# Y sums by accumulating DMA, eps on GpSimd, new order tables, in a fused attention, Mamba and mixture-of-experts layer

## The chip, the cores and the metric

The kernel runs on one core of one Trainium2 chip. The metric is the device time of one execution in microseconds. The engines are TensorE (PE; its weight loads are listed as PEld), VectorE (DVE), ScalarE (ACT), GpSimd (POOL) and SyncE (SP). Each runs its own instructions in a fixed order and waits on semaphores for the others.

## What is computed

Eight items (the batch) go through one layer. The numbers are F = 64, H = 4, L = 256, D = 256; 128 text tokens are put behind each item's 256, so T = 384 tokens.

```
tok:    q, k, v = projections of x           # per item
        y = sigmoid(q) * (ew @ (exp(k) * v)) / (ew @ exp(k))
        h = layernorm(y @ out_w + out_b + x)
h = concat([h, txt])                         # 384 tokens
attn:   xn = layernorm(h);  x_in, z = split(xn @ W_in)
        xc = silu(conv4(x_in));  dt, Bm, Cm = split(xc @ W_x)
        delta = softplus(dt @ W_dt + b_dt)
        for s in 16 states:                  # a scan over the tokens
            state[s] = state[s] * exp(delta * A[s]) + delta * xc * Bm[s]
        y = sum over s of state[s] * Cm[s]  +  xc * D
        h = h + layernorm(xn + (y * silu(z)) @ W_out)
ffn:    z = layernorm(h)
        two loops: zn = rmsnorm(z); 2 of 4 groups of 2 experts are weighted
                   z = z + sum over 8 experts of weight * (silu(zn @ w1) @ w2)
        h = h + z
```

Every layer norm divides by the root of the variance plus eps.

## The kernel before

Tokens, or the 512 inner channels as 4 blocks of 128, lie on the 128 partitions. All weights stay in SBUF. The work of an item is cut into stages, and each engine has a written list of stages in the order in which it runs them: START for the beginning, then PERIOD, repeated for the items (lines 51 to 198; `order()`, line 202, unrolls them). A "+" or "-" behind a stage means an item later or earlier. In the repeated part three items are in work at once: the attention of one (tok stages), the Mamba scan of the one before (widen, conv, delta, cast, db, scan, c_times, sum, finish, mamba_out), and the experts of the one before that (up, silu, down, add). Nothing but these lists and the semaphores sets the order.

The scan. For each of the 16 states s: TensorE spreads a row of Bm over the partitions (cast, line 510), VectorE multiplies it with delta * xc (db, line 847) and scans (scan, line 857), in two halves of 768 columns, since the product lies in two banks of PSUM. ScalarE makes the decay exp(delta * A) (line 660). The state goes into one of three buffers ST (RING = 3). Then GpSimd multiplies it with a row of Cm (c_times, line 1030; SP has loaded the row, spread over the partitions, line 398) and adds it to Y (sum, line 1040), both over 128x1536 float32. scan.s waits until sum.s-3 is done (line 856). State 15 is multiplied and added on VectorE (finish, lines 866 and 868), which waits for sum.14 and then multiplies with silu(z) (line 870); mamba_out on TensorE (line 518) waits for that. tap and abs of the next item also wait for the sums, as CONV and EX lie in the buffers of ST.

The layer norms. VectorE makes mean and variance (bn_stats, bn_aggr) and adds eps to the variance in an operation of its own: VE1 (line 751) and VE2 (line 769) in tok_stats and tok_norm, VE3 (line 879) and VE4 (lines 893 and 894) in out_stats and out_norm, SSE (line 897, stage ms) for the rms norm of loop 1 of the experts. GpSimd raises the result to the power -0.5 (pow1 to pow4, pow_z; lines 1017, 1020, 1043, 1046, 1050). VectorE then uses it in tok_norm (line 763), tok_x2 (line 773), out_norm, zn and z.

The chain between mix_out and turn_x2.0 on TensorE is: tok_stats (VectorE), pow1 (GpSimd), tok_norm (VectorE), pow2 (GpSimd), tok_x2 (VectorE). Between loop 0 and loop 1 of the experts: the last adds (VectorE), square (ScalarE), ms (VectorE), pow_z (GpSimd), zn.1 (VectorE), turn_z.1 (TensorE), high.1 (ScalarE, line 665), low.1 (VectorE, line 917), up.8.0 (TensorE).

At the beginning w1 is loaded twice, its largest value is found (w1_max, w1_top on VectorE, then a reduction over the partitions on GpSimd, line 1056), a scale is made from it (w1_scale), and w1 is split into two float16 parts (w1_split on ScalarE, w1_low on GpSimd, line 1060).

Of the kernel before, what the change touches and what calls it, by code (L numbers as in the profile page):

```python
# [13 lines left out]
P = 128  # L14
# [49 lines left out]
        cast.1 widen_z.3 cast.2 project.0+ cast.3 cast.4 cast.5 project.1+ cast.6 project.2+ project.3+ cast.7  # L64
        mix.0+ mix.1+ cast.8 turn_mixed+ mix_out+ cast.9 cast.10 cast.11 cast.12 turn_x2.0+ cast.13 turn_x2.1+
        cast.14 cast.15 widen_x.0+ widen_x.1+ widen_x.2+ widen_x.3+ mamba_out.0 mamba_out.1 mamba_out.2 dbc+
        delta.0+ delta.1+ delta.2+ turn_z.0.0 turn_z.0.1 turn_z.0.2 delta.3+ widen_z.0+ up.0.0 logits.0 cast.0+
        up.0.1 up.1.0 down.0.0 up.1.1 down.0.1 up.2.0 down.0.2 widen_z.1+ down.1.0 up.2.1 widen_z.2+ up.3.0
        widen_z.3+ down.1.1 down.1.2 cast.1+ down.2.0 up.3.1 down.2.1 down.2.2 up.4.0 cast.2+ down.3.0 down.3.1
        up.4.1 cast.3+ down.3.2 project.0++ up.5.0 cast.4+ up.5.1 down.4.0 up.6.0 down.4.1 down.4.2 cast.5+  # L70
        project.1++ down.5.0 down.5.1 up.6.1 down.5.2 up.7.0 project.2++ cast.6+ down.6.0 up.7.1 down.6.1
        project.3++ cast.7+ down.6.2 down.7.0 mix.0++ cast.8+ down.7.1 down.7.2 mix.1++ turn_mixed++ turn_z.1.0
        turn_z.1.1 turn_z.1.2 cast.9+ mix_out++ up.8.0 logits.1 up.8.1 cast.10+ up.9.0 down.8.0 up.9.1 down.8.1
        down.8.2 up.10.0 down.9.0 up.10.1 turn_x2.0++ up.11.0 cast.11+ turn_x2.1++ down.9.1 down.9.2 cast.12+
        down.10.0 up.11.1 cast.13+ up.12.0 down.10.1 down.10.2 cast.14+ down.11.0 down.11.1 up.12.1 down.11.2
# [34 lines left out]
        scan.9.1 db.10.0 scan.10.0 db.10.1 scan.10.1 db.11.0 tok_norm+ scan.11.0 db.11.1 scan.11.1 db.12.0  # L110
        scan.12.0 tok_x2+ db.12.1 scan.12.1 db.13.0 scan.13.0 db.13.1 scan.13.1 db.14.0 scan.14.0 db.14.1
        scan.14.1 db.15.0 scan.15.0 db.15.1 scan.15.1 conv.0+ conv.1+ conv.2+ finish.0 finish.1 conv.3+
        out_stats.0 out_stats.1 out_stats.2 out_norm bc+ xb.0+ z zn.0.0 zn.0.1 zn.0.2 xb.1+ xb.2+ low.0 xb.3+
        ope+ shift.0 del+ db.0.0+ weigh.0 add.0.0 add.0.1 add.0.2 add.1.0 scan.0.0+ db.0.1+ scan.0.1+ add.1.1
        add.1.2 db.1.0+ scan.1.0+ db.1.1+ scan.1.1+ add.2.0 add.2.1 db.2.0+ scan.2.0+ add.2.2 add.3.0 db.2.1+
# [1014 lines left out]
```

## Time and profile before

| | us |
|---|---|
| median of 3 runs | 1886.95 (1885.29 to 1888.73) |
| the profiled execution | 1886.55 |
| its span | 1884.7 |
| busy: PE, PEld | 1581.5 (84%), 1122.7 (60%) |
| busy: DVE, ACT, POOL | 1386.7 (74%), 1006.1 (53%), 907.5 (48%) |
| Y sums on POOL (line 1040) | 412.7 in 120 operations |
| products with C on POOL (line 1030) | 413.3 in 120 operations |

A busy share is a mean over the whole span. The span has a beginning without expert work (to about 260 us), seven stretches that are nearly alike, and an end in which only experts are left (from about 1711 us). Each is to be read for itself.

### The profile page before, as it was taken

What the parts mean: (1) busy time and instruction counts of PE and PEld (TensorE: products, weight loads), DVE (VectorE), ACT (ScalarE), POOL (GpSimd) and SP (SyncE); (2) the same over time, 40 slices, a digit from 0 to 9 for tenths busy, and PEclk for the clock granted to TensorE, in tenths of its full rate; (3) what the DMA queues carried; (4) which work ended last, traced back from release to release, by engine and by line L of the source; (5) the groups of instructions that cost most, each with busy time, mean ns of one, the idle gap of its engine ahead of it and who ended that gap; (6) DMA issues with size and microseconds to landing.
All of it is one profiled execution on the core that took longest, in us unless ns stands there. A gap on an engine that the chain in (4) does not pass through costs nothing. (4 is left out here: it accounts for less than half of the span.)

```text
span 1884.7 us, 21962 instructions
## 1 busy us (share of the span) xinstructions
PE 1581.5 (84%) x7792; PEld 1122.7 (60%) x7792; DVE 1386.7 (74%) x2137; ACT 1006.1 (53%) x1613; POOL 907.5 (48%) x309
## 2 busy tenths in 40 slices
PE   4533289889988999889988999889997899799989
PEld 2212157656665666656665666656665666567766
DVE  4497968987689867997689867997689867884121
ACT  0672259643875367643875367643874367542221
POOL 0478707770286507770286507771286507870000
PEclk8665689989998999999998999999998999899999
DMA  8201000100000000100000000000000000000000
GB/s 302 66 21 27 17 10 22 30 17 10 18 26 22 13 19 21 30 18 10 18 26 22 13 18 22 27 20 10 18 23 18 14 18 21 23 17 9 1 1 9
DMA packets 28424, 49.30 MB, mean 26 GB/s; under 512 B 3722, under 2 KB 24716, under 8 KB 28060
## 3 DMA queue, kind: packets, MB, share of 16 engines
q1 hardware_dynamic: 28316, 47.91, 8.3%
q8 instruction: 62, 1.02, 0.2%
q14 instruction: 46, 0.38, 0.1%
HBM read 44.36 MB, written 3.54 MB: 25 GB/s over the span
## 5 line engine op out<-in xcount | busy, mean ns | idle before, releaser
L418 PE MATMUL YP<-W,HH 128*128 128x256 f32 x3072 | 709.9, 380 | 3.9 <-DVE Z L981 3.9
L1030 POOL TENSOR_TENSOR ST<-ST,CB 128x1536 f32<-128x1536 f32 x120 | 413.3, 3445 | 472.1 <-DVE ST L857 472.0
L418 PEld LDWEIGHTS YP<-W,HH 128*128 128x128 f32 x3072 | 576.0, 190 | 104.8 <-ACT HH L678 12.7
L418 PE MATMUL HP<-ZNT,W 128*128 128x384 f16 x3072 | 556.1, 333 | 24.8 <-ACT HH L678 18.9
L857 DVE TENSOR_TENSOR_SCAN ST<-DA,MP 128x768 f32<-128x768 f32 x256 | 448.6, 1752 | 23.8 <-ACT DA L660 4.1
L678 ACT ACTIVATE HH<-HP,UNSCALE 128x384 f32<-128x384 f32 x512 | 283.4, 579 | 326.0 <-PE HP L418 221.8
L418 PEld LDWEIGHTS HP<-ZNT,W 128*128 128x128 f16 x3072 | 301.5, 100 | 241.9 <-ACT HH L678 32.7
L1040 POOL TENSOR_TENSOR U<-U,ST 128x1536 f32<-128x1536 f32 x120 | 412.7, 3439 | 9.4
L660 ACT ACTIVATE DA<-DEL,CHAN 128x383 f32<-128x383 f32 x512 | 271.8, 602 | 95.6 <-DVE ST L857 94.9
L847 DVE TENSOR_TENSOR MP<-DU,MP 128x768 f32<-128x768 f32 x256 | 245.7, 960 | 93.8 <-PE MP L418 80.4
L981 DVE SCALAR_TENSOR_TENSOR Z<-YP,COMB,Z 128x256 f32<-128x256 f32 x384 | 166.0, 476 | 142.4 <-PE YP L418 140.0
L678 ACT ACT_TABLE_LOAD x92 | 118.0, 1283 | 39.0 <-PE YP L418 37.8
L418 PE MATMUL MP<-X2T,WIN 128*128 128x384 f32 x256 | 102.9, 534 | 27.9 <-DVE ST L786 13.4
L418 PE MATMUL MP<-BC,PICK 128*128 128x384 bf16 x128 | 46.8, 366 | 81.0 <-DVE MP L847 80.3
L613 ACT ACTIVATE ST<-MP,CHAN 128x384 f32<-128x384 f32 x32 | 21.5, 671 | 129.4 <-PE MP L418 125.1
L418 PEld LDWEIGHTS MP<-X2T,WIN 128*128 128x128 f32 x256 | 50.3, 206 | 62.6 <-issue 30.8
L1043 POOL TENSOR_TENSOR RSTD<-VE,HALF 128x3 f32<-128x3 f32 x8 | 6.9, 862 | 149.9 <-DVE VE L879 149.9
L418 PEld LDWEIGHTS MP<-BC,PICK 128*128 128x128 bf16 x128 | 13.2, 103 | 109.0 <-DVE MP L847 103.7
L660 ACT ACT_TABLE_LOAD x59 | 75.7, 1283 | 1.1
L786 DVE SCALAR_TENSOR_TENSOR ST<-MP,CHAN,ST 128x383 f32<-128x383 f32 (+2 forms) x96 | 58.7, 614 | 14.5 <-ACT ST L613 12.2
L467 PE MATMUL MP<-IDENT,EK 128*128 128x128 f32 x48 | 11.6, 369 | 50.6 <-DVE EK L773 49.7
L518 PE MATMUL MP<-WOUT,SZ 128*128 128x256 f32 x192 | 47.4, 391 | 7.2 <-DVE SZ L870 7.2
(153 smaller groups left out, 1262.1 us busy)
## 6 DMA issues: line engine op xcount, KB each, us to landing
CB<-rows_c SPq DMA_DIRECT2D x128, 192.0 KB, 3.0
HH<-in_w SPq DMA_DIRECT2D x16, 512.0 KB, 4.5
W<-in_w SPq DMA_DIRECT2D x1, 4096.0 KB, 17.4
out_h<-Z SPq DMA_DIRECT2D x8, 384.0 KB, 2.6
X<-in_x SPq DMA_DIRECT2D x8, 256.0 KB, 3.7
WIN<-in_w_in SPq DMA_DIRECT2D x1, 1024.0 KB
H<-in_txt SPq DMA_DIRECT2D x8, 128.0 KB, 2.0
ROW<-in_rows SPq DMA_DIRECT2D x1, 512.0 KB
```

The costliest lines, as they stand in the source:

```text
L418: return nc.tensor.matmul(out_, lhsT, rhs, start=(k == 0), stop=(k == n - 1))
L467: mm = nc.tensor.transpose(MP[:, 3, tb * P:(tb + 1) * P], X2[:, tb, kb * P:(kb + 1) * P], IDENT[:, :])
L518: nc.tensor.matmul(mamba_out(tb), SZ[:, m, own], WOUT[:, m, :], start=(m == 0), stop=False)
L613: a.activation(CONV[:, m, :], MP[:, WIDE[m], 0:T], ACT.Identity, bias=CHAN[:, m, C_CONVB:C_CONVB + 1], scale=CHAN[:, m, TAPS - 1:TAPS]).th ...
L660: ins = a.activation(DA[:, n % DAS, m, 1:], DEL[:, m, 1:], ACT.Exp, scale=CHAN[:, m, C_A + s:C_A + s + 1])
L678: a.activation(HH[:, n % 2, fb, :], HP[:, fb % 2, 0:T], ACT.Silu, scale=UNSCALE[:, 0:1]).then_inc(silued, 1)
L786: ins = v.scalar_tensor_tensor(out=CONV[:, m, j:], in0=xin[:, 0:T - j], scalar=CHAN[:, m, TAPS - 1 - j:TAPS - j], in1=CONV[:, m, j:], op0= ...
L847: v.tensor_tensor(DB.rearrange("p (m t) -> p m t", m=HM), DU[:, own, :], MP[:, 2, 0:T].unsqueeze(1).to_broadcast([P, HM, T]), ALU.mult).th ...
L857: v.tensor_tensor_scan(wide(ST[:, s % RING, own, :]), wide(DA[:, n % DAS, own, :]), DB, 0.0, ALU.mult, ALU.add).then_inc(scanned, 1)
L981: v.scalar_tensor_tensor(out=z[:, tb, :], in0=y_out(c), scalar=COMB[:, n // E, tb, n % E:n % E + 1], in1=z[:, tb, :], op0=ALU.mult, op1=AL ...
L1030: g.tensor_tensor(ST[:, s % RING], ST[:, s % RING], CB[:, n % CBS, :].unsqueeze(1).to_broadcast([P, M, T]), ALU.mult).then_inc(hc_made, 1)
L1040: g.tensor_tensor(Y[:, :, :], Y[:, :, :], ST[:, s % RING], ALU.add).then_inc(y_summed, 1)
```

## The change

Each Y sum is no longer a GpSimd addition but a DMA from SBUF to SBUF that GpSimd issues and that adds its source to its destination. Its semaphore y_summed counts 16 for each DMA, so all waits on it are multiplied by 16. GpSimd issues a sum after waiting for the c_times of the same state and for the landing of the sum before.

The additions of eps move from VectorE into pow1 to pow4 and pow_z on GpSimd, against a tile EPS that is filled at the start (for VE4's first half and for SSE as a multiplication and addition with constants). The stage ms is gone. bn_aggr signals var1 to var4 itself.

All five order tables are new.

```diff
 RSTD1 and VE1, pow1 (pow2 and pow3 alike with VE2, VE3):
-                    pool.wait_ge(var1, i + 1)
+                    pool.wait_ge(var1, LB * (i + 1))
+                    g.tensor_tensor(VE1[:, :], MV_T[:, 0:LB, 1], EPS[:, 0:LB], ALU.add).then_inc(eps1, 1)
+                    pool.wait_ge(eps1, i + 1)
                     g.tensor_tensor(RSTD1[:, :], VE1[:, :], HALF[:, 0:LB], ALU.pow).then_inc(rstd1, 1)
 sum:
                     if s:
-                        pool.wait_ge(y_summed, n)
+                        pool.wait_ge(y_summed, 16 * n)
                     else:
                         pool.wait_ge(y_started, M * (i + 1))
-                    g.tensor_tensor(Y[:, :, :], Y[:, :, :], ST[:, s % RING], ALU.add).then_inc(y_summed, 1)
+                    g.dma_start(Y[:, :, :], ST[:, s % RING], accum_op=ALU.add).then_inc(y_summed, 16)
 pow_z:
-                    pool.wait_ge(ms_made, i + 1)
+                    pool.wait_ge(squared, TB * (i + 1))
+                    g.tensor_scalar(SSE[:, :], SS[:, :], 1.0 / D, RMS_EPS, ALU.mult, ALU.add).then_inc(rms_from, 1)
+                    pool.wait_ge(rms_from, i + 1)
                     g.tensor_tensor(RMS[:, :], SSE[:, :], HALF[:, 0:TB], ALU.pow).then_inc(rms_made, 1)
 VectorE:
-                    v.tensor_scalar(VE1[:, :], MV_T[:, 0:LB, 1], LN_EPS, None, ALU.add).then_inc(var1, 1)
-                    v.tensor_scalar(VE2[:, :], MV_T[:, LB:, 1], LN_EPS, None, ALU.add).then_inc(var2, 1)
-                elif stage == "ms":
-                    v.tensor_scalar(SSE[:, :], SS[:, :], 1.0 / D, RMS_EPS, ALU.mult, ALU.add).then_inc(ms_made, 1)
                     if half == 0 and s >= RING:
-                        dve.wait_ge(y_summed, (S - 1) * i + s - RING + 1)
+                        dve.wait_ge(y_summed, 16 * ((S - 1) * i + s - RING + 1))
...
```

The parts of the repeated tables that the prediction speaks of, old and new:

```diff
 TensorE
-        mix.0 cast.8- down.7.1-- down.7.2-- mix.1 turn_mixed turn_z.1.0--
-        turn_z.1.1-- turn_z.1.2-- cast.9- mix_out up.8.0-- logits.1-- up.8.1-- cast.10- up.9.0-- down.8.0--
-        up.9.1-- down.8.1-- down.8.2-- up.10.0-- down.9.0-- up.10.1-- turn_x2.0 up.11.0-- cast.11- turn_x2.1
-        down.9.1-- down.9.2-- cast.12- down.10.0-- up.11.1-- cast.13- up.12.0-- down.10.1-- down.10.2-- cast.14-
-        down.11.0-- down.11.1-- up.12.1-- down.11.2-- up.13.0-- cast.15- up.13.1-- down.12.0-- up.14.0--
-        widen_x.0 widen_x.1 down.12.1-- widen_x.2 down.12.2-- down.13.0-- up.14.1-- mamba_out.0- 
+        mix.0 down.6.1-- down.6.2-- mix.1
+        cast.8- down.7.0-- down.7.1-- turn_mixed down.7.2-- mix_out turn_z.1.0-- turn_z.1.1-- turn_z.1.2--
+        cast.9- up.8.0-- logits.1-- up.8.1-- up.9.0-- down.8.0-- cast.10- up.9.1-- down.8.1-- turn_x2.0
+        down.8.2-- up.10.0-- down.9.0-- up.10.1-- turn_x2.1 down.9.1-- cast.11- down.9.2-- up.11.0-- down.10.0--
+        down.10.1-- cast.12- up.11.1-- down.10.2-- up.12.0-- cast.13- down.11.0-- up.12.1-- down.11.1-- cast.14-
+        down.11.2-- up.13.0-- down.12.0-- up.13.1-- cast.15- down.12.1-- down.12.2-- up.14.0-- widen_x.0
+        widen_x.1 down.13.0-- widen_x.2 up.14.1-- down.13.1-- mamba_out.0-
 VectorE
-        db.8.0- add.7.1-- add.7.2-- scan.8.0- ms-- tok_y.1 zn.1.0-- zn.1.1-- zn.1.2-- db.8.1- scan.8.1- db.9.0-
-        low.1-- scan.9.0- tok_stats db.9.1- shift.1-- scan.9.1- tok_norm db.10.0- scan.10.0- weigh.1-- add.8.0--
-        add.8.1-- tok_x2 db.10.1- add.8.2-- add.9.0-- scan.10.1-
+        db.7.1- tok_y.0 add.6.0-- add.6.1-- scan.7.1- tok_y.1 add.6.2-- add.7.0-- db.8.0- scan.8.0- add.7.1--
+        add.7.2-- db.8.1- zn.1.0-- zn.1.1-- zn.1.2-- scan.8.1- low.1-- tok_stats db.9.0- scan.9.0- tok_norm
+        shift.1-- db.9.1- scan.9.1- tok_x2 weigh.1-- add.8.0-- add.8.1-- add.8.2-- db.10.0- scan.10.0-
 GpSimd
-        c_times.7- sum.7- pow_z-- h2-- c_times.8- sum.8- pow1 c_times.9- sum.9- pow2 beta c_times.10- sum.10-
+        c_times.6- sum.6- c_times.7- sum.7- pow_z-- h2-- c_times.8- sum.8- pow1 pow2 c_times.9- sum.9- beta
```

And of the tables of the beginning: on GpSimd `w1_scale pow1 pow2 beta w1_low.0 ...` becomes `pow1 pow2 beta w1_scale w1_low.0 ...`, with w1_low.6 and w1_low.7 behind c_times.3 and c_times.4; on VectorE `w1_top tok_stats tok_norm w1_scale tok_x2 conv.0` becomes `tok_stats tok_norm w1_max.7 tok_x2 w1_top w1_scale conv.0`; on ScalarE w1_split.0 stands behind tap.1 instead of ahead of x2t.0, and the last two splits behind decay.5 and decay.6. On SP, x_load and txt_load change places and two loads of w1 and one of C move by a few places.

## Rows read from the trace of the kernel before

**Rows 1.** Windows: start:end, length; busy PE, PEld, DVE, ACT, POOL; clock, DMA share, GB/s.
```profile
100.00:240.00 140.00, 47.48 (x117) 26.02 (x116) 118.74 (x115) 51.08 (x95) 105.81 (x33) 0.57 0.08 22
...
650.00:870.00 220.00, 199.39 (x1021) 144.29 (x1020) 175.88 (x276) 126.19 (x202) 112.20 (x38) 0.98 0.07 19
```

**Rows 2.** Waits of TensorE, 650 to 865 us: us in total, times, longest.
```profile
PE MP L418 <- DVE MP L847: 4.4, 5, 2.4
```

**Rows 3.** Timeline 770 to 815 us: start, duration, instruction, [idle before <- what ended it].
```profile
775.78 1.27 DVE L897 TENSOR_SCALAR SSE<-SS 128x3 f32<-128x3 f32 x1
...
779.75 1.08 PE L447 MATMUL MP<-IDENT,SG 128*128 128x128 f32 x4 [5.10 <-DVE SG L743]
...
780.63 1.49 PE L531 MATMUL HP<-IDENT,ZN 128*128 128x128 f32 x6
...
784.10 0.95 DVE L917 TENSOR_TENSOR ZNT<-HP,ZNT 128x768 f16<-128x768 f32 x1
...
788.02 2.16 DVE L751 TENSOR_SCALAR VE<-MV_T 128x2 f32<-128x2 f32 x1
...
794.31 3.43 POOL L1030 TENSOR_TENSOR ST<-ST,CB 128x1536 f32<-128x1536 f32 x1 [3.34 <-DVE ST L857]
794.46 7.14 DVE L763 SCALAR_TENSOR_TENSOR H<-H,RSTD,ROW 128x256 f32<-128x256 f32 x2
...
810.46 1.05 DVE L773 TENSOR_SCALAR EK<-H,MV_T,RSTD 128x256 f32<-128x256 f32 x3
...
811.56 0.86 PE L467 MATMUL MP<-IDENT,EK 128*128 128x128 f32 x3 [4.64 <-DVE EK L773]
```

**Rows 4.** One line of the kernel, 763: duration in ns, smallest/median/largest.
```profile
L763 DVE SCALAR_TENSOR_TENSOR H<-H,RSTD,ROW x16: 469/3566/3668, 49.6 to 1436.3; 128x256 f32<-128x256 f32 x16
```

**Rows 5.** Groups by line and shape: busy us, mean ns | idle before, releaser.
```profile
L868 DVE TENSOR_TENSOR U<-U,ST 128x768 f32<-128x768 f32 x16 | 15.3, 958 | 0.5
...
L447 PE MATMUL MP<-IDENT,SG 128*128 128x128 f32 x32 | 8.2, 408 | 37.7 <-DVE SG L743 37.7
...
L1020 POOL TENSOR_TENSOR RSTD<-VE,HALF 128x3 f32<-128x3 f32 x8 | 6.9, 863 | 15.0 <-DVE VE L769 15.0
```

**Rows 6.** Chain that ended last: start, us; one up (12 matmuls) and one down (8).
```profile
1676.98 1.95 PE HP L418 x12
1678.93 1.73 PE YP L418 x8
```

**Rows 7.** DMA issues: count, KB each, median us from issue to landing.
```profile
HH<-in_w SPq DMA_DIRECT2D x16, 512.0 KB, 4.5
W<-in_w SPq DMA_DIRECT2D x1, 4096.0 KB, 17.4
out_h<-Z SPq DMA_DIRECT2D x8, 384.0 KB, 2.6
...
H<-in_txt SPq DMA_DIRECT2D x8, 128.0 KB, 2.0
```

**Rows 8.** Timeline of the first scan: first c_times, last scan, sum.14.
```profile
107.54 3.44 POOL L1030 TENSOR_TENSOR ST<-ST,CB 128x1536 f32<-128x1536 f32 x1 [15.69 <-DVE ST L857]
...
218.09 1.75 DVE L857 TENSOR_TENSOR_SCAN ST<-DA,MP 128x768 f32<-128x768 f32 x1
...
219.68 3.43 POOL L1040 TENSOR_TENSOR U<-U,ST 128x1536 f32<-128x1536 f32 x1
```

**Rows 9.** Timeline of the beginning: pow1 behind the reduction, and conv.0.
```profile
48.79 0.73 POOL L1017 TENSOR_TENSOR RSTD<-VE,HALF 128x2 f32<-128x2 f32 x1 [8.57 <-issue]
...
62.30 1.92 DVE L786 SCALAR_TENSOR_TENSOR ST<-MP,CHAN,ST 128x383 f32<-128x383 f32 x3 [7.89 <-ACT ST L613]
```

**Rows 10.** Timelines of TensorE and GpSimd: cast.11, sum.14, mamba_out.0 of one item.
```profile
815.58 0.33 PE L418 MATMUL MP<-BC,PICK 128*128 128x384 bf16 x1
...
846.12 3.43 POOL L1040 TENSOR_TENSOR U<-U,ST 128x1536 f32<-128x1536 f32 x1
...
861.09 1.89 PE L518 MATMUL MP<-WOUT,SZ 128*128 128x256 f32 x8
```

More of the change, by code:

```diff
@@ L71 @@
[L71 to L75, printed above, removed]
@@ new lines @@
+        up.7.1 mix.0++ down.6.1 down.6.2 mix.1++ cast.8+ down.7.0 down.7.1 turn_mixed++ down.7.2 mix_out++
+        turn_z.1.0 turn_z.1.1 turn_z.1.2 cast.9+ up.8.0 logits.1 up.8.1 up.9.0 down.8.0 cast.10+ up.9.1 down.8.1
+        turn_x2.0++ down.8.2 up.10.0 down.9.0 up.10.1 turn_x2.1++ down.9.1 cast.11+ down.9.2 up.11.0 down.10.0
+        down.10.1 cast.12+ up.11.1 down.10.2 up.12.0 cast.13+ down.11.0 up.12.1 down.11.1 cast.14+ down.11.2
+        up.13.0 down.12.0 up.13.1 cast.15+ down.12.1 down.12.2 up.14.0 widen_x.0++ widen_x.1++ down.13.0
@@ L110 @@
[L110 to L114, printed above, removed]
@@ L120 @@
-        zn.1.2 db.8.1+ scan.8.1+ db.9.0+ low.1 scan.9.0+ tok_stats++ db.9.1+ shift.1 scan.9.1+ tok_norm++
-        db.10.0+ scan.10.0+ weigh.1 add.8.0 add.8.1 tok_x2++ db.10.1+ add.8.2 add.9.0 scan.10.1+ db.11.0+
-        scan.11.0+ db.11.1+ scan.11.1+ add.9.1 add.9.2 db.12.0+ scan.12.0+ db.12.1+ scan.12.1+ db.13.0+
-        scan.13.0+ db.13.1+ scan.13.1+ add.10.0 add.10.1 db.14.0+ scan.14.0+ add.10.2 add.11.0 db.14.1+
-        scan.14.1+ add.11.1 add.11.2 db.15.0+ scan.15.0+ db.15.1+ scan.15.1+ finish.0+ conv.0++ add.12.0
@@ new lines @@
+        add.5.1 add.5.2 db.6.1+ scan.6.1+ db.7.0+ tok_kv.3++ scan.7.0+ db.7.1+ tok_y.0++ add.6.0 add.6.1
+        scan.7.1+ tok_y.1++ add.6.2 add.7.0 db.8.0+ scan.8.0+ add.7.1 add.7.2 db.8.1+ zn.1.0 zn.1.1 zn.1.2
+        scan.8.1+ low.1 tok_stats++ db.9.0+ scan.9.0+ tok_norm++ shift.1 db.9.1+ scan.9.1+ tok_x2++ weigh.1
+        add.8.0 add.8.1 add.8.2 db.10.0+ scan.10.0+ add.9.0 db.10.1+ scan.10.1+ add.9.1 add.9.2 db.11.0+
+        scan.11.0+ db.11.1+ scan.11.1+ add.10.0 add.10.1 db.12.0+ scan.12.0+ db.12.1+ scan.12.1+ db.13.0+
@@ new lines @@
+        add.10.2 add.11.0 scan.13.0+ db.13.1+ scan.13.1+ add.11.1 add.11.2 db.14.0+ scan.14.0+ db.14.1+
+        scan.14.1+ db.15.0+ add.12.0 add.12.1 scan.15.0+ db.15.1+ scan.15.1+ conv.0++ finish.0+ finish.1+
+        conv.1++ conv.2++ out_stats.0+ out_stats.1+ add.12.2 add.13.0 out_stats.2+ out_norm+ conv.3++ zn.0.0+
+        zn.0.1+ zn.0.2+ z+ add.13.1 add.13.2 low.0+ bc++ xb.0++ add.14.0 xb.1++ xb.2++ add.14.1 xb.3++ add.14.2
+        add.15.0 ope++ add.15.1 add.15.2 del++ shift.0+ weigh.0+ add.0.0+ add.0.1+ add.0.2+ add.1.0+ db.0.0++
@@ L140 @@
+        c_times.12 c_times.13 sum.12 c_times.14 sum.13 sum.14 pow3 pow4 c_times.0+ sum.0+ c_times.1+ sum.1+
+        c_times.2+ sum.2+ c_times.3+ sum.3+ c_times.4+ sum.4+ c_times.5+ sum.5+ c_times.6+ sum.6+ c_times.7+
+        sum.7+ pow_z h2 c_times.8+ sum.8+ pow1++ pow2++ c_times.9+ sum.9+ beta++ c_times.10+ sum.10+ c_times.11+
+        sum.11+ c_times.12+ sum.12+ c_times.13+ sum.13+ c_times.14+ sum.14+ pow3+ pow4+ c_times.0++
     """,
@@ new lines @@
+        add.11.1-- add.11.2-- db.14.0- scan.14.0- db.14.1- scan.14.1- db.15.0- add.12.0-- add.12.1-- scan.15.0-
+        db.15.1- scan.15.1- conv.0 finish.0- finish.1- conv.1 conv.2 out_stats.0- out_stats.1- add.12.2--
+        add.13.0-- out_stats.2- out_norm- conv.3 zn.0.0- zn.0.1- zn.0.2- z- add.13.1-- add.13.2-- low.0- bc xb.0
+        add.14.0-- xb.1 xb.2 add.14.1-- xb.3 add.14.2-- add.15.0-- ope add.15.1-- add.15.2-- del shift.0-
+        weigh.0- add.0.0- add.0.1- add.0.2- add.1.0- db.0.0 scan.0.0 db.0.1 scan.0.1
```

224 lines of the change are left out of this document (109 added, 115 removed).

## The prediction

> **What bounds the kernel now.** I read the table of windows first, then TensorE's waits in one steady stretch, then the stretch of time in which the longest of them fall, and last the two places without cover: the first scan and the end of each scan.
>
> In the steady part TensorE is busy for 199 of 220 us and GpSimd for 112, so the Y sums that leave GpSimd free no engine that sets the pace there. From 100 to 240 us it is the other way round: TensorE 47, GpSimd 106, VectorE 119 of 140 [rows 1]. So the change is worth something in three places: TensorE's waits in the steady part, the first scan, and whatever the longer or shorter chain of sums does to the end of a scan.
>
> TensorE's largest steady waits are 5.1 us at turn_mixed, 4.6 us at turn_x2 [rows 3] and 4.4 us in five casts [rows 2]. The first two come from VectorE. mix.1 is followed directly by turn_mixed, so the whole of tok_y.1 is waited for. In the chain behind mix_out stand an addition of eps to a 128x2 tile of 2.16 us and two normalizing operations of 7.14 us together, which began 0.15 us after a c_times on GpSimd [rows 3]; the same operation took 0.47 us at its shortest [rows 4]. VectorE is held up there by GpSimd.
>
> **The change, part by part.** Times are against the profiled execution, 1886.55 us with a span of 1884.7; the median of the runs is 1886.95, the same for this purpose.
>
> *The eps additions.* Six small VectorE operations per item go (VE1, VE2, VE3, two of VE4, SSE); GpSimd gets the same six, in front of its five pows. VectorE loses 2.16 us for VE1 and 1.27 us for SSE where GpSimd was in the way [rows 3]. On GpSimd no tensor_scalar is shown; the nearest are the pows on tiles of the same size, 0.86 us [rows 5]; bounds nothing and the 3.43 us of a whole Y sum [rows 8]. I take 0.86 for each. They lie on the chains mix_out to turn_x2 and loop 0 to loop 1 of the experts, so both get 0.7 to 0.9 us per pow in exchange.
>
> *The tables in the steady part.* New between mix.1 and turn_mixed: a cast and two downs, 2 x 1.73 us [rows 6], and 0.2 more, with the ms of 1.27 gone from VectorE: the 5.1 us go. Between mix_out and turn_x2.0 the cover falls from six ups and four downs to four and two, that is by 2 x 1.95 + 2 x 1.73 = 7.4 us [rows 6], partly replaced by the turn_z that now stand there. The chain shortens by more: GpSimd now waits at pow2 directly behind pow1 instead of running c_times.9 and sum.9 in between, so the two normalizing operations should take 0.94 instead of 7.14, VE1's 2.16 go, and tok_x2 is put ahead of weigh.1 and of the first adds, about 5 us more (L763 ended at 801.6, the statistics behind it took some 1.2, yet L773 began at 810.46 [rows 3]); 1.6 us of eps come in. So the 4.6 us go too. A new wait comes: mix_out no longer stands between turn_z.1 and up.8.0, so TensorE waits for high.1 and low.1, from the turn's end at 782.12 to low.1's at 785.05 [rows 3], less 0.3 us of cover, 2.6 us. Sum 5.1 + 4.6 - 2.6 = 7.1; I take 6.0, as cast.10 will wait about 1 us for db.9.1, which now stands behind tok_norm and shift.1. This holds for items 2 to 7: TensorE's idle time before turn_mixed is 37.7 us in all [rows 5], six times 5.1 and 7 us for the two items of the beginning. 6 x 6.0 = 36 us.
>
> *A Y sum as a DMA.* 120 GpSimd additions of 3.43 us [rows 8] become 120 accumulating DMAs of 768 KB. GpSimd issues sum.s only when sum.s-1 has landed; behind that wait stand c_times.s+1 and, at their places, pow1, pow2, pow_z and h2, and scan.s+3 waits for the landing. One sum per landing: call this the turn. Before, it was c_times plus sum, 6.9 us where nothing else held it. Now c_times runs under the DMA, so the turn is issue, transfer and hand-over. Not shown by the trace. Lower bound: a store of half the size, 2.6 us; upper: a load of 512 KB, 4.5 us, three times for two reads and a write of 768 KB, 13.5 us [rows 7]. In between, for two reads (1536 KB): the line through the stores and small loads (128 KB 2.0, 384 KB 2.6) gives 2.6 + 1152 x 0.6/256 = 5.3; the line through the loads (512 KB 4.5, 4096 KB 17.4) gives 4.5 + 1024 x 12.9/3584 = 8.2. The sum reads SBUF as the store does and writes it as the loads do; I take the middle, 6.8, and 0.2 for the hand-over: 7.0 us.
>
> The row of the 512 KB load shows 4.5 us [rows 7]. The Trainium skill (DMA: Bandwidth & Descriptors, "Anatomy of one DMA") puts a DMA that GpSimd issues at 2.0 us plus its bytes at 436 GB/s; for 512 KB that is 3.2 us, so the loads of this trace, which SP issues, are slower than the rule. An estimate by it, with both operands read as the skill says of an addition in a DMA (Collectives: The Full Stack, "The bandwidth ceiling"), is 5.6 us for a sum; the total would then be that of the first rival.
>
> *The first scan.* From the first c_times at 107.54 to the end of sum.14 at 223.11 [rows 8] it lasts 115.6 us, 3.44 and 15 turns of 7.47. A turn of 7.0 takes off 7 us, of which I count 5, since VectorE's own last scan ends only at 219.84 [rows 8]. The start itself: pow1 no longer stands behind the reduction over partitions, which held GpSimd for 8.57 us up to 48.79 [rows 9]. But VectorE's w1_scale, which waits for that reduction, now stands directly ahead of conv.0, and GpSimd begins it only behind beta, by my estimate near 54: 54 + 8.6 + 1.5 for w1_scale itself, 64 against conv.0's 62.30 [rows 9], so +2. Moving two w1_splits and w1_lows into the scan costs nothing: ACT and GpSimd have room there. Together -3.
>
> *The end of a scan.* From cast.11 to mamba_out.0 the new table holds 12 downs, 8 ups, 5 casts and 3 widens, 41 us by the prices of [rows 6] (a widen 1.3, a cast 0.2), against 39.5 in the old, where it took 45.5 [rows 10]. The chain beside it: scan.10.1's end, c_times 3.45, five turns, and 4.8 for finish (six operations of 0.96 [rows 5] less the one ahead of the wait). Before, sum.14 ended at 849.55 [rows 10], 34.6 us after the first c_times of that run, and finish, broken up by conv and adds, was over before mamba_out began at 861.09, 46.2 us after it. At 7.0 the chain is 3.45 + 35 + 4.8 = 43.2, with scan.10.1 up to 3 us later against cast.11 than before. A wash; every us of turn above costs 5 us in seven items, 35 us, and 15 in the first scan.
>
> *The rest*: the memset of EPS, SP's two swaps, the waits counted in sixteens: under 0.1 us each, before any work or beside it. The c_loads share the DMA engines with the sums; that is in the turn's price.
>
> Sum: 1886.55 - 36 - 3 = 1847.55, so **1848 us**.
>
> **The rivals.**
> *A short turn* (5.5 us: the store's line and the hand-over). For it: the sum reads SBUF as the store does. Against: every load's row. The end stretch loses the cast waits, 4 of 4.4 us [rows 2] in seven items, 28 us: 1820.
> *A long turn*, the other side. Its place is sum.10 to sum.14 and the first scan, its price 50 us per us of turn above 7 or so. -36 + 35 x (T - 7) + 15 x (T - 7.47) + 2 is zero at T = 7.8: from there the kernel is slower. At 8.5, the loads' line and a hand-over, 1886.55 - 36 + 52.5 + 15.5 + 2 = 1920. Above about 9 the whole scan no longer fits between cast.0 and mamba_out and each us costs 15 per item: at the bound of 13.5 beyond 2400. For it: loads in this trace stay far below the store's rate.
> *The waits only move.* TensorE, VectorE and GpSimd run fixed orders; if pow1 sits behind sum.8's wait, or low.1 behind scan.8.1, the 36 us come back elsewhere: 1886.55 - 3 = 1884. For it: three engines hand over in the same 30 us. Against: the chain shrinks by more than its cover.
>
> **How the numbers follow.** Forecast (turn 6.2 to 7.7, 1820 to 1880): 0.42. Short turn: 0.19. Long turn: 0.29. Waits only move: 0.10, of which 0.06 no change, 0.03 faster, 0.01 slower. No change means within 0.2%, 3.8 us, about what measurement can tell. Faster 0.42 + 0.19 + 0.03 = 0.64, same 0.06, slower 0.30. The range goes from 1812, a short turn with 8 us more from VectorE, to 1930, a turn of 8.7; beyond lie about 0.2, nearly all above. The likeliest case's own range is 1820 to 1880.
>
> **What would show it.** In the changed profile: the issues of successive sums on GpSimd 7 us apart in the first scan, where they follow each other; the operation of L763 at 0.5 us; no wait of 5 us at turn_mixed or turn_x2, 2 to 3 us at up.8.0; TensorE's waits on casts and mamba_out unchanged. Sums spaced 8 us or more, with TensorE waiting for finish or casts, would make it wrong; so would waits for GpSimd's rstd longer than now.

## The result and the profile after

The changed kernel takes 1776.3 us (median of four runs, 1774.6 to 1777.1) against 1887.8 us, a ratio of 0.941 with a 95% interval of 0.9394 to 0.9426. The direction was forecast; the gain of 110 us on the 1886.55 of the prediction is nearly three times the forecast 39, and the time lies below the stated range.

First the page of the changed kernel: busy time of the engines, then the group of the Y sums (line, operation | busy us, mean ns | idle before), then the sums' DMAs (KB, us from issue to landing).

```profile
PE 1558.6 (88%) x7792; PEld 1110.3 (63%) x7792; DVE 1342.1 (76%) x2090; ACT 1084.5 (61%) x1673; POOL 612.7 (35%) x357
...
L1035 POOL DMA_DIRECT2D U<-ST x120 | 106.6, 888 | 112.0 <-DMA U<-ST 93.5
...
U<-ST POOLq DMA_DIRECT2D x120, 768.0 KB, 6.4
```

A sum is 6.4 us from issue to landing; its issue takes 0.89 us of GpSimd's time. GpSimd is busy for 295 us less, VectorE for 45 us less. The six small operations per item that VectorE lost had taken 29.7 us of that (24.2 of it VE1 and SSE, held up); the rest, in balance, is in operations that it still runs.

The first scan, as GpSimd issues the sums (answers to [rows 8]):

```profile
107.85 3.44 POOL L1025 TENSOR_TENSOR ST<-ST,CB 128x1536 f32<-128x1536 f32 x1 [15.69 <-DVE ST L854]
111.61 1.17 POOL L1035 DMA_DIRECT2D U<-ST  x1 [0.32 <-POOL ST L1025]
...
118.77 0.89 POOL L1035 DMA_DIRECT2D U<-ST  x1 [1.63 <-DMA U<-ST]
...
211.37 0.87 POOL L1035 DMA_DIRECT2D U<-ST  x1 [1.81 <-DMA U<-ST]
217.67 0.86 POOL L1035 DMA_DIRECT2D U<-ST  x1 [5.42 <-DMA U<-ST]
```

The last sum is issued at 217.67 and lands near 224; before, the last addition ended at 223.11. Of the 14 spacings between issues eight are 6.3 to 7.2 us and six 7.6 to 10.0, the mean is 7.6. Before, the mean was 7.8, and sums that followed each other directly were 6.9 apart. The chain of sums by itself has gained nothing. But finish.0 starts 3.9 us earlier (224.09 instead of 227.95): on VectorE it stands behind conv, which waits for ScalarE's tap, and tap starts at 217.22, released by the landing of sum.13, instead of 221.07, released by TensorE.

The windows that answer to [rows 1], and one steady period, from one item's first finish operation to the next one's; then the same period of the kernel before:

```profile
100.00:240.00 140.00, 52.74 (x135) 29.71 (x135) 117.30 (x117) 55.94 (x101) 72.98 (x37) 0.59 0.51 106
650.00:870.00 220.00, 211.93 (x1118) 153.53 (x1117) 184.08 (x301) 161.49 (x244) 75.23 (x44) 1.00 0.35 74
609.49:805.40 195.91, 186.80 (x976) 135.43 (x975) 166.04 (x259) 138.32 (x210) 74.45 (x43) 1.00 0.39 82
```

```profile
636.18:848.26 212.08, 191.50 (x975) 137.77 (x974) 171.98 (x265) 125.49 (x200) 111.30 (x38) 0.98 0.07 20
```

The period falls from 212.1 to 195.9 us. TensorE is busy 4.7 us less for the same work (its granted clock is 1.00 instead of 0.98, so it spends nearly no time at the lower of its two levels) and idle 11.5 us less. By these marks the 110 us are 3.9 up to the first finish, 6.2 in the period behind it, 101.5 in the six others, and -1.4 at the end.

What TensorE still waits for in that period of the changed kernel (us in total, times, longest):

```profile
PE HP L416 <- DVE ZNT L908: 1.9, 1, 1.9
PE MP L516 <- DVE SZ L867: 1.8, 1, 1.8
PE MP L465 <- DVE EK L770: 1.7, 1, 1.7
PE MP L416 <- DVE MP L844: 1.5, 2, 1.3
PE HP L416 <- ACT HH L676: 1.0, 2, 0.6
```

The wait of 5.1 us at turn_mixed and the one for conv are gone; turn_x2's has shrunk from 4.6 to 1.7 [rows 3], the casts' from 4.4 [rows 2] to 1.5, and the new one at up.8.0 (line 908, low.1) is 1.9. The timeline of VectorE and GpSimd that answers to [rows 3]:

```profile
746.13 0.48 POOL L1008 TENSOR_TENSOR VE<-MV_T,EPS 128x2 f32<-128x2 f32 x1
...
747.44 0.88 DVE L761 SCALAR_TENSOR_TENSOR H<-H,RSTD,ROW 128x256 f32<-128x256 f32 x2
...
749.53 0.19 POOL L1013 TENSOR_TENSOR VE<-MV_T,EPS 128x3 f32<-128x3 f32 x1 [2.13 <-DVE MV_T L712]
...
752.82 4.15 DVE L770 TENSOR_SCALAR EK<-H,MV_T,RSTD 128x256 f32<-128x256 f32 x3
...
752.99 3.52 POOL L1025 TENSOR_TENSOR ST<-ST,CB 128x1536 f32<-128x1536 f32 x1 [2.33 <-DVE ST L854]
...
757.46 2.17 DVE L933 TENSOR_TENSOR PR<-PR,SM 128x12 f32<-128x12 f32 x1
757.46 2.13 POOL L1018 TENSOR_TENSOR H<-H,ROW 128x768 f32<-128x768 f32 x1
```

The two normalizing operations take 0.88 instead of 7.14 us. But tok_x2, 1.05 before, now takes 4.15, beside a c_times that began 0.17 us later, and a tiny operation of weigh.1 takes 2.17, as long as beta on GpSimd beside it. The hold-up by GpSimd is smaller, and stands elsewhere.

### The profile page after: what moved, and what is told of

Same layout as the page of the kernel before. It is cut to its first block and busy times, and to the rows that moved or that the text cites. A ratio compares the mean times of both kernels' runs of the same rounds, so it can differ in the third digit from the quotient of the medians.

```text
span 1774.6 us, 22039 instructions
## 1 busy us (share of the span) xinstructions
PE 1558.6 (88%) x7792; PEld 1110.3 (63%) x7792; DVE 1342.1 (76%) x2090; ACT 1084.5 (61%) x1673; POOL 612.7 (35%) x357
## 5 line engine op out<-in xcount | busy, mean ns | idle before, releaser
L658 ACT ACTIVATE DA<-DEL,CHAN 128x383 f32<-128x383 f32 x512 | 270.4, 602 | 55.8 <-DVE ST L854 54.9
L1035 POOL DMA_DIRECT2D U<-ST x120 | 106.6, 888 | 112.0 <-DMA U<-ST 93.5
L416 PE MATMUL MP<-X2T,WIN 128*128 128x384 f32 x256 | 105.4, 545 | 22.1 <-DVE MP L844 9.2
L516 PE MATMUL MP<-WOUT,SZ 128*128 128x256 f32 x192 | 50.8, 411 | 22.1 <-DVE SZ L867 20.8
L516 PEld LDWEIGHTS MP<-WOUT,SZ 128*128 128x128 f32 x192 | 37.3, 205 | 31.1 <-DVE SZ L867 24.2
```

The source lines that it names most:

```text
L416: return nc.tensor.matmul(out_, lhsT, rhs, start=(k == 0), stop=(k == n - 1))
L516: nc.tensor.matmul(mamba_out(tb), SZ[:, m, own], WOUT[:, m, :], start=(m == 0), stop=False)
L658: ins = a.activation(DA[:, n % DAS, m, 1:], DEL[:, m, 1:], ACT.Exp, scale=CHAN[:, m, C_A + s:C_A + s + 1])
L1035: g.dma_start(Y[:, :, :], ST[:, s % RING], accum_op=ALU.add).then_inc(y_summed, 16)
```

## The experiments

The change has three parts: tables (T), sums as DMAs (S), eps on GpSimd (E). Each line gives the median, the ratio to the kernel before with its interval, and the mean of the five steady periods from the second finish to the seventh.

```
kernel             us       ratio  95%             period
before             1887                            212.4
T                  1811.1   0.959  0.9574-0.9607   201.2
S                  1861.7   0.986  0.9833-0.9881   209.2
E                  1865.8   0.988  0.9866-0.9893   208.4
S+E                1864.6   0.988  0.9852-0.9908   209.7
T+E                1813.2   0.960  0.9583-0.9618   201.3
T+S                1790.2   0.949  0.9479-0.9507   197.9
T+S+E (changed)    1776.3   0.941  0.9394-0.9426   195.6
```

**The tables alone** (sums and eps as before; ms put back ahead of zn.1).

> The five new order tables alone: the Y sums stay GpSimd additions, the eps additions stay on VectorE (the stage ms is put back ahead of zn.1). Theory A, the order does it: TensorE's waits at turn_mixed (5.1 us) and turn_x2 (4.6 us) are gone without any help from the sums, and most of the 110 us with them: 1785 to 1805 us, a steady period of 197 to 201 us against 212 before and 195 after. Theory B, the sums do it: with GpSimd still adding (3.4 us per state) VectorE's small operations are held up as before, pow1 sits behind a whole sum.8, and the waits come back at turn_x2 and up.8.0: 1830 to 1850 us, a period of 205 or more.

1811.1 us, 76 of the 110, between the two theories. TensorE's waits in one period:

```profile
PE MP L463 <- DVE EK L769: 5.1, 1, 5.1
PE HP L414 <- DVE ZNT L913: 1.9, 1, 1.9
PE MP L414 <- DVE MP L843: 1.9, 3, 1.1
```

turn_mixed's wait is gone, the casts' and ScalarE's are halved or less, but turn_x2's is not 4.6 but 5.1. Why, VectorE and GpSimd show:

```profile
769.73 7.32 DVE L769 TENSOR_SCALAR EK<-H,MV_T,RSTD 128x256 f32<-128x256 f32 x3
769.89 3.51 POOL L1026 TENSOR_TENSOR ST<-ST,CB 128x1536 f32<-128x1536 f32 x1 [2.63 <-DVE ST L853]
773.48 3.42 POOL L1036 TENSOR_TENSOR U<-U,ST 128x1536 f32<-128x1536 f32 x1
```

tok_x2 starts 0.16 us ahead of c_times.9 and ends when sum.9 does. At this place the new order only moved the hold-up from tok_norm to tok_x2.

**The sums alone, with eps, and the tables with eps.**

```diff
-g.tensor_tensor(Y[:, :, :], Y[:, :, :], ST[:, s % RING], ALU.add).then_inc(y_summed, 1)
+g.dma_start(Y[:, :, :], ST[:, s % RING], accum_op=ALU.add).then_inc(y_summed, 16)   # waits x 16
```

> Only the Y sums become accumulating DMAs; order tables and eps as before. Theory A: the waits of 5.1 us at turn_mixed and 4.6 us at turn_x2 come from the order and stay; a turn of 6.4 instead of 6.9 us takes 5 us off the first scan and little else: 1870 to 1885 us. Theory B: VectorE is held up less, its busy time falls by 30 us or more, the two normalizing operations take under 2 us together instead of 7.1, the wait at turn_x2 falls below 2 us: 1825 to 1850 us.

> Sums as DMAs and eps on GpSimd in the old order tables (the stage ms is taken out of VectorE's). Theory A: the old order keeps the waits; 1860 to 1880 us, at most 10 us below the sums alone. Theory B: the chains through VectorE are shorter by what GpSimd held up, so 1815 to 1840 us. A third theory, C, that the eps additions matter by themselves: 20 us or more below the sums alone.

> The new tables and eps on GpSimd, but the Y sums back as GpSimd additions: what the sums as DMAs are worth in the new order. Theory A: 1780 to 1800 us, 5 to 20 us above the changed kernel's 1776. Theory B: 1825 us or more, 50 us above it. The turn of the first scan goes back to 6.9 us or more (spacing of the sums) under both, which is 8 us of it.

S is worth 25.5 us in the old order, between the two theories; on T it is worth 21 (1811.1 to 1790.2), on T+E 37 (1813.2 to 1776.3), again between the two theories. S+E came as theory A has it. Of the 25.5, 6 come up to the first finish (227.95 to 221.99; the last sum is issued at 214.45 there). The rest goes with VectorE: its busy time falls by 55.8 us (1386.7 to 1330.9) with the same 2137 instructions. Groups of the kernel before, then of S (busy us, mean ns | idle before): the same operations, the same order.

```profile
L763 DVE SCALAR_TENSOR_TENSOR H<-H,RSTD,ROW 128x256 f32<-128x256 f32 x16 | 44.6, 2829 | 2.8 <-POOL RSTD L1017 2.8
...
L751 DVE TENSOR_SCALAR VE<-MV_T 128x2 f32<-128x2 f32 x8 | 13.3, 1666 | 0.3
L897 DVE TENSOR_SCALAR SSE<-SS 128x3 f32<-128x3 f32 x8 | 10.9, 1368 | 0.6 <-ACT ZN L684 0.6
```

```profile
L763 DVE SCALAR_TENSOR_TENSOR H<-H,RSTD,ROW 128x256 f32<-128x256 f32 x16 | 25.5, 1630 | 1.8 <-POOL RSTD L1017 1.8
...
L751 DVE TENSOR_SCALAR VE<-MV_T 128x2 f32<-128x2 f32 x8 | 1.3, 169 | 0.3
L897 DVE TENSOR_SCALAR SSE<-SS 128x3 f32<-128x3 f32 x8 | 1.1, 143 | 0.6 <-ACT ZN L684 0.6
```

With the sums gone from GpSimd, ms and VE1 take 0.14 and 0.17 us instead of 1.37 and 1.67. The Trainium skill (SBUF — State Buffer, "Who interferes with whom") says that the two engines share one pair of ports to SBUF, that a tensor_scalar of VectorE can take it whole, and that whoever issues first holds the other up. The traces agree in the lengths: tok_x2 takes 1.05 us by itself, 4.15 beside one GpSimd operation, 7.32 beside two. Its three operations one by one (ns, smallest/median/largest), in the changed kernel and in T:

```profile
L770 DVE TENSOR_SCALAR EK<-H,MV_T,RSTD x3: 390/401/3527, 752.8 to 756.6; 128x256 f32<-128x256 f32 x3
L769 DVE TENSOR_SCALAR EK<-H,MV_T,RSTD x3: 389/3521/3576, 769.7 to 773.5; 128x256 f32<-128x256 f32 x3
```

For each GpSimd operation of 3.4 to 3.5 us beside it, one of the three takes just as long, and the others keep their 0.4 us.

**Eps alone, and the change without it.**

> The kernel before with the eps additions on GpSimd and nothing else (the stage ms is taken out of VectorE's table). Theory 1, in the old order GpSimd's sums and c_times stand ahead of every pow, so VectorE's additions were hidden: 1883 to 1892 us. Theory 2, VectorE's additions of 1.3 to 2.2 us (ms, VE1) lie on TensorE's path: 1870 to 1880 us.

> The changed kernel with the eps additions back on VectorE: new tables and sums as DMAs, the stage ms ahead of zn.1. By the two pairs measured (tables alone 1811.1, with eps 1813.2; sums alone 1861.7, with eps 1864.6) eps on GpSimd is worth nothing or costs 2 to 3 us: 1771 to 1779 us. The rival, that with the sums gone the chain through VectorE is the one that sets the time and the additions of 1.8 to 2.2 us count: 1785 us or more, with TensorE's waits at up.8.0 and turn_x2 longer by 1 to 2 us each.

E alone is worth 23 us, so the reading of the pairs T, T+E and S, S+E as "worth nothing" was wrong; for the change without E the rival came true. E takes ms and VE1 off VectorE; S makes the same two short; hence S+E gains no more than either. With the old order the three end close together (208.4 to 209.7 us a period) and all still wait 3.9 to 4.0 us at turn_mixed; that this is one common limit is likely, not shown. In S the wait that left turn_x2 (4.6 to 0.7) is found partly at conv (1.8 to 3.2). In T, pow1 stands behind a sum.8 of 3.4 us, which hides VE1 (1.80 us there), and E is worth nothing; in T+S no sum stands there, VE1 is held up by c_times.8 (1.81 us), and E is worth 14. The waits are not those that the rival names: without E the waits at up.8.0 are no longer (9.5 us in 1100 against 9.6) and those at turn_x2 by 0.4 us a period. Of the 11.3 us in the five periods TensorE's busy time makes 9.3 (946.0 against 936.7, granted clock 0.99 against 1.00).

**tok_x2 ahead of scan.9.1**, in the changed kernel and in T.

```diff
-db.9.1- scan.9.1- tok_x2 weigh.1--
+db.9.1- tok_x2 scan.9.1- weigh.1--
```

> The changed kernel with tok_x2 moved ahead of scan.9.1 on VectorE. In the changed kernel tok_x2 begins 0.17 us ahead of c_times.9 and its three operations take 4.15 us. Theory 1, GpSimd's operation holds up VectorE's: tok_x2 now runs before c_times.9 can start, takes 1.4 us or less, ends 4 us earlier, the wait of 1.7 us at turn_x2 goes: 1762 to 1770 us. Theory 2, the three operations are slow by themselves or the block only moves to the next operations of the chain: no change, 1773 to 1780 us.

> New tables alone (sums and eps as before, 1811.1 us) with tok_x2 ahead of scan.9.1. There tok_x2 takes 7.32 us beside c_times.9 and sum.9, and TensorE waits 5.1 us at turn_x2. Theory 1, what the sums as DMAs are worth in the steady part is this one held-up operation: tok_x2 takes 1.4 us, the wait goes and with it the lower clock behind it: 1765 to 1780 us, a period of 193 to 196 us, so the sums need not move at all. Theory 2, GpSimd's 3.4 us per sum hold up VectorE wherever they fall: the wait comes back at the expert adds, casts or mamba_out, 1795 to 1811 us.

1779.8 us (0.9421 to 0.9449) and 1809.0 us (0.9575 to 0.9603): no gain against the changed kernel and against T, theory 2 in both. tok_x2 is short now and the wait at turn_x2 is gone, but the next operation beside c_times.9 is held up instead:

```profile
946.85 1.05 DVE L770 TENSOR_SCALAR EK<-H,MV_T,RSTD 128x256 f32<-128x256 f32 x3
...
949.64 3.44 POOL L1025 TENSOR_TENSOR ST<-ST,CB 128x1536 f32<-128x1536 f32 x1 [3.10 <-DVE ST L854]
...
950.02 3.08 DVE L933 TENSOR_TENSOR PR<-PR,SM 128x12 f32<-128x12 f32 x1
```

and TensorE waits for a cast (2.3 us) or, in T, for the adds (3.4 us).

**turn_x2.0 two places earlier, and one later.**

```diff
-cast.10- up.9.1-- down.8.1-- turn_x2.0 down.8.2-- up.10.0--
+cast.10- turn_x2.0 up.9.1-- down.8.1-- down.8.2-- up.10.0--   (early_turn)
+cast.10- up.9.1-- down.8.1-- down.8.2-- turn_x2.0 up.10.0--   (late_turn; cast.11 behind down.9.2)
```

> The changed kernel with turn_x2.0 moved ahead of up.9.1 and down.8.1 on TensorE: nothing that TensorE waits for comes earlier, so its wait at turn_x2 grows from 1.7 us by the cover taken away, 1.9 + 1.7 us, to about 5.3 us. It is a test of the clock term. Theory 1, a wait of 5 us costs its own length only: 3.6 us in 6.4 periods, 1799 us, TensorE's busy time per period stays at 187 us and the granted clock at 1.00. Theory 2, behind such a wait the granted clock falls for some us, and the matmuls behind it take longer: busy time per period 190 to 191 us, a granted clock below 0.9 in the 8 us behind the wait, 1815 to 1825 us.

> The changed kernel with two moves on TensorE: turn_x2.0 one place later, behind down.8.2, and cast.11 one place later, behind down.9.2. The reverse of early_turn. Theory 1, the order decides: the wait of 1.5 us at turn_x2 goes, 1763 to 1768 us. Theory 2, VectorE (weigh.1, the adds and db.10 beside c_times.9) sets the pace in this stretch, as tok_x2 ahead of scan.9.1 showed: the wait goes to cast.11 or to a down that waits for an add, 1773 to 1780 us.

early_turn takes 1805.6 us (0.9555 to 0.9587), between the theories: over five periods the wait at turn_x2 grows by 17.4 us, and TensorE's busy time by 13.7. Behind the wait the granted clock is 0.59 (a period, and 8 us in it):

```profile
820.15:1020.76 200.61, 190.96 (x976) 137.43 (x975) 166.24 (x260) 138.55 (x210) 74.34 (x43) 0.97 0.37 79
964.00:972.00 8.00, 5.34 (x17) 3.30 (x18) 7.59 (x23) 1.14 (x2) 4.91 (x3) 0.59 0.59 118
```

late_turn takes 1776.8 (0.9391 to 0.9436), no change: the 7.3 us that TensorE waited at turn_x2 in 1100 us go, the casts' waits rise from 8.1 to 12.1. Theory 2, mostly.

**beta later, then a filler.** late_turn with beta behind sum.10, and that with eight matmuls without use between cast.9 and up.8.0.

```diff
-sum.9- beta c_times.10- sum.10-
+sum.9- c_times.10- sum.10- beta
```

> late_turn (turn_x2.0 and cast.11 one place later) with beta on GpSimd behind sum.10 instead of ahead of c_times.10. In the changed kernel an operation of weigh.1 takes 2.17 us beside beta, and 0.2 without. Theory 1, that stretch is paced by VectorE as GpSimd holds it up: VectorE is 2 us ahead, the casts' waits of 12.1 us in 400 to 1500 fall to 6 or less: 1762 to 1770 us. Theory 2, the hold-up only moves to the operations beside the later beta: 1772 to 1780 us.

> late_beta with 8 matmuls without use (some 1.4 us) on TensorE between cast.9 and up.8.0, where TensorE waits 1.9 us for the low part of ZNT in every period. By the clock theory the few dips that are left behind that wait go: 0 to 6 us below late_beta. By the other, no change, or up to 10 us more at the two items of the end, where the matmuls may stand in the way.

late_beta takes 1765.8 us (0.9344 to 0.9375), late_beta_fill 1760.8 (0.9311 to 0.9339). Both beat the changed kernel. The operation of weigh.1 is down to 0.17 us and the casts' waits from 12.1 to 5.0:

```profile
947.12 0.17 DVE L931 TENSOR_TENSOR PR<-PR,SM 128x12 f32<-128x12 f32 x1
```

VectorE, held up by GpSimd, did pace this stretch: theory 1. The filler's 5 us are not explained: the profiled spans are 1759.6 and 1759.4 us.

**Single moves in the old order.**

```diff
-mix.0 cast.8- down.7.1-- down.7.2-- mix.1 turn_mixed
+mix.0 mix.1 cast.8- down.7.1-- down.7.2-- turn_mixed        (before_turn)
-down.6.0-- up.7.1-- down.6.1-- project.3 cast.7-
+down.6.0-- cast.7- up.7.1-- down.6.1-- project.3            (before_cast7)
-widen_z.2- down.2.2-- widen_z.3- up.4.1-- cast.2-
+cast.2- widen_z.2- down.2.2-- widen_z.3- up.4.1--           (before_cast2)
-mix.1 turn_mixed
+mix.1 fill-- turn_mixed                                     (before_fill)
```

> The kernel before with one move on TensorE: mix.1 ahead of cast.8, down.7.1 and down.7.2, so that these (3.7 us) stand between mix.1 and turn_mixed. The prediction's first term alone. By its counting (a wait is worth its own length) the wait of 5.1 us falls to 1.4: 3.7 us in 6.4 periods, 1863 us. With the clock term (busy time of TensorE per period falls too, from 191.5 to about 189): 1845 to 1855 us. A third theory, the wait only moves, as down.7.2 and so the last adds, zn.1 and up.8.0 come 1.9 us later: 1875 to 1887 us, with a new wait at turn_z.1 or up.8.0.

> The kernel before with 24 matmuls without use (as long as two up stages, some 3.9 us at the full clock, written to a bank that is free there) between mix.1 and turn_mixed, in items 2 to 7. No wait of the chain changes: turn_mixed still starts when VectorE has finished tok_y.1. It tells the clock term by itself. Theory 1, the granted clock falls because TensorE stood still: the dips behind turn_mixed (0.85 and 0.73 of 8 us, 3.4 us of work lost) go, 3.4 us in 6 periods, 1862 to 1870 us. Theory 2, the fall of the clock has nothing to do with the wait: 1885 to 1895 us.

> The kernel before with one move: cast.7 on TensorE ahead of up.7.1, down.6.1 and project.3, so that VectorE no longer waits 1.9 us for it, 23 us ahead of turn_mixed. Nothing that TensorE waits for in turn_mixed's neighbourhood is covered better. Theory 1, VectorE's ordered path sets the period: its 1.9 us come off the wait of 5.1 us at turn_mixed and off the chain behind it: 2 us or more in 6.4 periods, 1868 to 1876 us. Theory 2, cover at the place of the wait is what counts (the prediction's counting): 1884 to 1890 us.

> The kernel before with one move: cast.2 on TensorE ahead of widen_z.2, down.2.2, widen_z.3 and up.4.1, so that VectorE waits for it up to 7.5 us less, 55 us ahead of turn_mixed. Theory 1, VectorE gains the 7.5 us for all that follows: 5 us a period, 1850 to 1860 us. Theory 2, VectorE is held again by the next casts, which TensorE runs no earlier (cast.7, 1.9 us today): 1880 to 1890 us, with longer waits of VectorE at the later casts.

before_turn takes 1939.7 us, 3% slower (1.0263 to 1.0294), which none of the three theories had. Cover at turn_mixed, made alone and of these stages, is a loss: mix.1 now waits 3.9 us for tok_y.0, and turn_mixed still 5.3, since cast.8 and down.7.2 come later, and db.8.0 and add.7.2, which need them, stand ahead of tok_y.1 on VectorE. The waits sum to 1.7 us more per period, TensorE's busy time to 8.0 more (a period, and 8 us behind the second wait):

```profile
649.43:871.30 221.87, 199.49 (x975) 142.91 (x974) 169.44 (x265) 125.30 (x200) 111.23 (x38) 0.94 0.06 19
802.00:810.00 8.00, 8.00 (x31) 7.22 (x30) 6.30 (x6) 4.82 (x7) 6.74 (x3) 0.50 0.05 16
```

before_fill is the reverse: the clock stays up at turn_mixed (1.00, where the kernel before has 0.85 and 0.73), and the time is the same, 1887.7 (0.9987 to 1.0009).

```profile
853.03:1064.74 211.71, 193.49 (x999) 138.02 (x998) 171.81 (x266) 125.50 (x200) 110.94 (x38) 0.99 0.07 20
993.00:1001.00 8.00, 6.48 (x45) 5.05 (x42) 7.72 (x11) 2.77 (x5) 4.49 (x4) 1.00 0.07 18
```

Of the 193.5 us some 3.9 are filler, so the useful work took 1.5 us less than the 191.0 before; the casts' waits grew from 24.0 to 33.7 us over 1100 us. So the clock follows the standing still, as theory 1 has it, but a faster TensorE only waits sooner there: at this place of the old order the clock was not a cost of its own. before_cast2 takes 1878.9 us (0.9949 to 0.9975), nearest to theory 2, though the waits went elsewhere: VectorE's waits for casts fall from 11.5 to 5.2 us, its waits for the downs rise from 3.6 to 7.8, turn_mixed keeps its 5.1. before_cast7 takes 1908.1 (1.0104 to 1.0138), outside both theories, and does not tell them apart: the cast that VectorE waits for was cast.6; cast.7, moved ahead of the db.6.1 that frees its bank, brought TensorE a wait of 2.2 us.

**The turn.** Each sum as two DMAs of 384 KB, side by side (half_sums) or one after the other (seq_sums).

> The changed kernel with each sum as two accumulating DMAs of 384 KB, each with a chain of its own, so that two are in flight. A test of what the turn is made of. Theory 1, the transfer: the DMA engines are busy 0.38 of 195 us for 15 sums, 4.9 us a sum, so the turn falls from 6.4 to 5.2 to 5.8 us, finish.0 starts 1 to 2 us earlier, the wait at mamba_out (1.5 us a period) falls and the first scan ends up to 10 us earlier: 1757 to 1768 us. Theory 2, VectorE and c_times set the first scan by now and the second issue (0.9 us) delays c_times: 1774 to 1785 us.

> The changed kernel with each sum as two accumulating DMAs of 384 KB one after the other, the second issued when the first has landed: a longer turn, 8.3 to 9 us by the line through 768 KB (6.4) and an issue of 0.9. A test of the price that the prediction put on the turn (35 us in the items and 15 in the first scan per us above 7). By that price, 2.2 us more are 1840 to 1886 us. The rival, that the new tables leave slack in the items and only the first scan pays (15 turns): 1800 to 1815 us.

half_sums takes 1786.5 us (0.9441 to 0.9485). The halves land after 5.2 us and TensorE's waits for finish fall from 7.6 to 2.4 us, as theory 1 has it, but the casts' rise from 8.1 to 11.9, and the kernel is 10 us slower, just above theory 2. TensorE is idle no longer than in the changed kernel (40.0 us in the five periods against 41.2); what grew is its busy time, 2.6 us a period (949.9 against 936.7), at a granted clock of 0.98 instead of 1.00. One period of half_sums:

```profile
613.67:811.62 197.95, 189.97 (x976) 137.07 (x975) 166.90 (x259) 138.42 (x210) 87.64 (x58) 0.98 0.40 81
```

seq_sums takes 2083.3 (1.1025 to 1.1072), far above both theories: a half by itself lands after 4.0 us, finish.0 of the first item comes at 263.1 instead of 224.1, 2.6 us for each of 15 turns, and the period is 232.4 us, 37 longer, 14 us for each us of turn. Sums that follow each other are 9.7 us apart in it.

## Why the prediction fell short

*The step that failed* is the sentence that the Y sums leave GpSimd free no engine that sets the pace in the steady part, and with it the term of 6.0 us a period. S alone gives about 20 us outside the first scan, S on T and E about 30. The prediction saw VectorE held up by GpSimd at one place (7.14 us) and gave its removal to the tables. T shows that they only moved it, to tok_x2 (7.32); the sums nearly halved it (4.15). Of the 71 us between forecast and result some 30 belong here: sums and eps on top of T were to give the 5 of the first scan and gave 35.

*The term of the tables, mis-sized*, is the other 41 us (1886.55 - 36 + 2 against T's 1811.1): 5.1 + 4.6 - 2.6, less 1.1 for cast.10, against 11.2 us a period measured for T (212.4 to 201.2). Of its parts the 5.1 went and the new wait was 1.9 instead of 2.6; the 4.6 did not go by the tables. What was not counted are the waits of 4.4 us in casts (to 1.9), for ScalarE's silu (2.3 to 0.3) and for conv (1.8 to 0), which the new order shrank too, and 1.8 us of TensorE's busy time (959.7 to 950.9 in the five periods). Nor is cover at one place worth its length: before_turn, which gave turn_mixed its cover by running cast.8 and two downs later, lost 53 us; VectorE needed them earlier.

*Eps* as a trade of 0.7 to 0.9 us each way: the addition costs GpSimd 0.19 to 0.48 us, and E alone gains 23. VE1's 2.16 were counted inside the 7.1, SSE's 1.27 inside the 5.1.

*Right by luck*: the first scan. T moves the first finish by +1.9 us, S by -6.0, and the changed kernel by -3.9 against the forecast -3, but by an earlier tap and not by a shorter chain of sums. The forecast -5 came from a turn of 7.47 us before, a mean that holds pauses in which no sum waited for another; by the 6.9 that the prediction gives for sums in a row, a turn of 7.0 takes nothing off.

*Right*: the turn (7.0 with hand-over; 6.4 to landing, 6.3 to 7.2 between issues in a row); the end of a scan as nearly a wash (1.8 us for finish now). The estimate by the Trainium skill (DMA: Bandwidth & Descriptors, "Anatomy of one DMA"), 5.6 us, was too short by 0.8. For a long turn the larger price, 15 us per item, is near what seq_sums shows (14 over its whole 2.6 us); the smaller one, 50 us in all for each us up to a turn of 9, was too low: to the 9.7 us of seq_sums the two prices give some 180 us, and it lost 307. So that rival's mechanism is real, and at most 2.6 us more of turn is a large loss. The rival that the waits only move describes single moves (tok_x2 ahead of scan.9.1, late_turn, before_turn, before_cast2), not the whole.

*The signs* came nearly all: 0.49 us for an operation of what was L763, no wait of 5 us, 1.9 us at up.8.0. Only the casts and mamba_out did not stay as they were (4.4 to 1.5 us, and 1.8 new). They could not tell the forecast from a gain three times as large.

*Open*: which of the moves in the tables make up T's 76 us. The engines' tables were not exchanged one by one, and three single moves gave -8, +21 and +53 us. How much TensorE's faster clock adds to the changed kernel is not settled either. Half of what S and E gain on T in the five periods, 14 of 28 us, is busy time of the same matmuls (950.9 to 936.7), and early_turn, half_sums and the filler point to a lost clock that costs there; but in the first two the waits moved as well, and the filler's gain shows in no profile.

## What to carry to other kernels

When several engines run fixed orders and wait for each other in turn, the length of a wait is not what its removal is worth: ask which engine's sequence sets the period, and what on it is held up. An operation that takes many times its shortest duration, beside another engine's long operation, is time on that sequence; taking the long operation away (here, to a DMA) helped at several such places at once, while a single move may only choose the next victim (tok_x2 ahead of scan.9.1) or find a place where nothing is held (beta). Parts of a change that shorten the same sequence need not add, and one part can be worth nothing until another has removed what hid it.

## What the hardware showed unexpectedly

An accumulating DMA from SBUF to SBUF that GpSimd issues takes 4.0 us for 384 KB and 6.4 for 768 KB; two of 384 KB in flight take 5.2 each. Its issue takes GpSimd 0.85 to 1.2 us (median 0.88), the half no less than the whole (0.87 in seq_sums). One and the same operation of 12 elements per partition on VectorE takes 0.17 us, 2.17 or 3.08, by what GpSimd does at the time. And with nearly the same total of TensorE's waits per period (22.1 us in before_turn, 20.4 before) its busy time is 8 us longer in before_turn, where waits of 3.9 and 5.3 us lie close together: behind the second the granted clock is 0.50, the lower of the two levels, for all of the 8 us from 802 on. That their closeness is the reason is not shown.
